# Rearranged low parts, tanh and mix buffers at the start of a last stage, and nine unread products on TensorE

**Profile.** How to read it: one execution, slowest core, us unless ns; L and a number is a source line. 1 busy time by engine, 2 the same in 40 slices (tenths; PEclk the granted TensorE clock), 3 DMA queues, 4 the chain that set the end, 5 groups by cost and what they waited for, 6 DMA issues and landing times.

```text
span 1319.4 us, 28363 instructions
## 1 busy us (share of the span) xinstructions
PE 1256.0 (95%) x10607; PEld 904.2 (69%) x10607; DVE 888.3 (67%) x1576; ACT 570.9 (43%) x1039; POOL 556.8 (42%) x459
## 2 busy tenths in 40 slices
PE   9999999999999978886999999999998999999998
PEld 7777677777777667621546766766775788887887
DVE  6985677777676556564547766676675977777762
ACT  4355345534442555453562443344336434333331
POOL 3313642553251200000339666965734544454540
PEclk9999999999999989999999999999998999999999
DMA  9875455235411768899993653464423111111100
GB/s 352 223 183 187 133 183 175 78 113 150 142 65 45 242 196 263 311 400 358 394 355 113 204 184 108 151 221 147 128 64 128 64 64 64 64 54 41 64 29 35
DMA packets 126503, 213.59 MB, mean 162 GB/s; under 512 B 27610, under 2 KB 49370, under 8 KB 122332
## 3 DMA queue, kind: packets, MB, share of 16 engines
q1 hardware_dynamic: 126427, 212.57, 48.0%
HBM read 129.92 MB, written 82.62 MB: 161 GB/s over the span
## 4 chain that ended last, share of the span: by engine, by line
PE 78%; DVE 9%; DMA 4%; issue 3%; ACT 2%; SPq 2%; POOL 1%; DVEq 0%; ACTq 0%; POOLq 0%
PE b L157 12%; PE b L158 11%; PE b L159 11%; PE b L1648 5%; PE b L1847 5%; PE b L1848 4%; PE b L1849 4%; PE b L1619 4%; PE b L1754 4%; PE b L1762 3%; PE b L2147 3%; PE b L2181 2%; PE b L2165 2%; PE b L1668 2%; DMA s_rp<-e_chosen 1%
## 5 line engine op out<-in xcount | busy, mean ns | idle before, releaser
L1176 ACT ACTIVATE a_pr<-b 120x512 f32<-120x512 f32 x252 | 130.1, 603 | 88.5 <-PE b L1648 88.5
L1382 DVE TENSOR_REDUCE a_mx<-b 128x4 f32<-128x480 f32 x256 | 151.9, 651 | 13.5 <-PE b L1619 13.3
L1056 POOL TENSOR_TENSOR a_rp<-a_rp,a_b2s 128x512 f32<-128x512 f32 x96 | 120.5, 1293 | 23.9 <-DMA a_rp<-s_rp 23.9
L1095 POOL TENSOR_TENSOR a_atl<-a_pvs,a_ath 128x512 fp32r<-128x512 f32 x64 | 81.3, 1307 | 79.2 <-ACT a_ath L1220 79.2
L1847 PE MATMUL b<-a_woh,a_ath 128*128 128x512 f32 x256 | 104.7, 409 | 3.1 <-POOL a_atl L1095 3.1
L157 PE MATMUL b<-a_xth,a_wqh 128*128 128x512 f32 x256 | 104.2, 407 | 0.7 <-DVE a_xtl L1357 0.3
L158 PE MATMUL b<-a_xtl,a_wqh 128*128 128x512 f32 x256 | 101.6, 397 | 0.0
L159 PE MATMUL b<-a_xth,a_wql 128*128 128x512 f32 x256 | 101.6, 397 | 0.0
L1848 PE MATMUL b<-a_wol,a_ath 128*128 128x512 f32 x256 | 101.4, 396 | 0.0
L1849 PE MATMUL b<-a_woh,a_atl 128*128 128x512 f32 x256 | 101.3, 396 | 0.0
L1527 DVE SCALAR_TENSOR_TENSOR a_x<-b,a_gate,a_x 128x512 f32<-128x512 f32 (+1 forms) x64 | 47.8, 747 | 69.5 <-PE b L1849 69.5
(11 more groups left out here) (252 smaller groups left out, 3142.6 us busy)
## 6 DMA issues: line engine op xcount, KB each, us to landing
a_rp<-s_rp SPq DMA_DIRECT2D x128, 256.0 KB, 4.6
s_x<-a_x SPq DMA_DIRECT2D x16, 1024.0 KB, 4.3
s_rp<-e_chosen SPq DMA_DIRECT2D x16, 1024.0 KB, 7.7
s_rp<-e_xc SPq DMA_DIRECT2D x16, 1024.0 KB, 8.6
e_w<-in_w SPq DMA_DIRECT2D x56, 256.0 KB, 4.8
a_xr<-in_x_t SPq DMA_DIRECT2D x8, 1024.0 KB, 6.5
a_x<-in_x SPq DMA_DIRECT2D x8, 1024.0 KB, 10.4
s_xn<-a_xn SPq DMA_DIRECT2D x8, 1024.0 KB, 4.7
```

The lines of the kernel that those rows point to most:

```text
L1056: pool.tensor_tensor(rp[:, t, a], rp[:, t, a], b2s[:, :], ALU.add).then_inc(rp_biased, 1)
L1095: pool.tensor_tensor(quarter(atl, q), quarter(pvs, q), f(quarter(ath, q)), ALU.subtract).then_inc(a_lo, 1)
L1176: act.activation(pr[:, h % RING, :], bank[k][0:S2, :], ACT.Exp, scale=SCALE)\
L1382: dve.tensor_reduce(mx[:, t, :, r], bank[k][:, 0:HJ * S2].rearrange("p (a s) -> p a s", a=HJ), AX.X, ALU.max).then_inc(free[k], 1)
```

**Old kernel.**

| what | us |
|---|---|
| median of 3 runs (1322.17 to 1325.87) | 1325.18 |
| the profiled execution's own time | 1321.2 |
| its span | 1319.4 |
| TensorE matmul busy | 1256.0 (95%) |
| VectorE busy | 888.3 (67%) |
| ScalarE busy | 570.9 (43%) |
| GpSimd busy | 556.8 (42%) |
| share of TensorE in the chain that ended last | 78% |
| from the start of one output product (1018.53) to that of the next (1018.77) | 0.24 |

**Task.**

```python
def L1_ffn(x, W_r, W_k, W_v, mu_r, mu_k):          # x already normalised
    x_prev = concatenate([zeros((B, 1, C)), x[:, :-1, :]], axis=1)
    xr = mu_r * x + (1.0 - mu_r) * x_prev
    xk = mu_k * x + (1.0 - mu_k) * x_prev
    r = sigmoid(einsum('btc,dc->btd', xr, W_r))
    k = einsum('btc,dc->btd', xk, W_k)
    return r * einsum('btc,dc->btd', square(relu(k)), W_v)

x = x + tanh(g_xattn[1]) * L1_xattn(layernorm(x), ctx, ctx, mask, ...)   # 16 heads, 120 keys, ctx @ Wo.T + bo
x = x + tanh(g_ffn[1]) * L1_ffn(layernorm(x), W_r, W_k, W_v, mu_r, mu_k)
```

**Modification.** In the attention's last turn ScalarE makes the high parts of weight 0 after the copies of the values' high parts, and TensorE makes nine products of the output weight with itself behind the spread, into the bank of the sums, where nothing reads them. The first mix of the stage uses all four mix buffers. In the first turn of the last stage, VectorE makes the low parts of weight 2 before the mixes for the next turn and not after them, and ScalarE takes each chunk of that mix behind one of the four tanh.

```diff
@@ attention, scalar, turn
             values(3)
-            if merge and last:
-                after[0].high_parts(act, 0)
...
             if merge and last:
                 after[0].tanh_gate(act)
+                after[0].high_parts(act, 0)
                 after[0].high_parts(act, 1)
                 after[0].mixes_high(act, 0, 1)
@@ attention, tensor, turn
             spread()
+            if merge and last_:
+                for _ in range(9):
+                    pe.matmul(bank["m"][:, :], woh[:, 0, 0:P], woh[:, 0, :], start=True, stop=True)
@@ feed_forward
+    def first_mix(j, a):
+        return isinstance(j, int) and j == 0 and a == 0
+
+    def mix_slot(j, a, c):
+        return mix[:, c // 2 if first_mix(j, a) else a, c % 2]
@@ mixes_low
-            pool.tensor_tensor(xm[a][1][:, c], mix[:, a, c % 2], f(xm[a][0][:, c]), ALU.subtract)\
+            pool.tensor_tensor(xm[a][1][:, c], mix_slot(j, a, c), f(xm[a][0][:, c]), ALU.subtract)\
@@ mixes_high
-            act.activation(xm[a][0][:, c], mix[:, a, c % 2], ACT.Copy).then_inc(mix_hi[a], 1)
+            act.activation(xm[a][0][:, c], mix_slot(j, a, c), ACT.Copy).then_inc(mix_hi[a], 1)
@@ mixes
-            if c >= 2:
+            if c >= 2 and not first_mix(j, a):
                 dve.wait_ge(mix_lo[a], C * j + c - 1)
-            dve.scalar_tensor_tensor(out=mix[:, a, c % 2], in0=dif[:, c], scalar=mu[:, a, c:c + 1],
+            if i is None and a == 1 and c < 2:
+                dve.wait_ge(mix_lo[0], 3 + c)
+            dve.scalar_tensor_tensor(out=mix_slot(j, a, c), in0=dif[:, c], scalar=mu[:, a, c:c + 1],
@@ feed_forward, scalar, turn
                 if isinstance(i, int) and i == 0:
                     high_parts(act, 2)
-                mixes_high(act, i + 1, 0, (0, 1))
+                else:
+                    mixes_high(act, i + 1, 0, (0, 1))
             for t in range(NT):
...
                 act.activation(th[:, t], bank[f"f_r{t % 2}"][:, :], ACT.Tanh, scale=0.5)\
                    .then_inc(free[f"f_r{t % 2}"], 1)
-                if not last_turn(i) and t < 2:
+                if isinstance(i, int) and i == 0:
+                    mixes_high(act, i + 1, 0, (t,))
+                elif not last_turn(i) and t < 2:
                     mixes_high(act, i + 1, 0, (2 + t,))
@@ feed_forward, vector, turn
             if not last_turn(i):
-                mixes(dve, steps, i, i + 1, 0)
                 if isinstance(i, int) and i == 0:
                     low_parts(dve, 2)
+                mixes(dve, steps, i, i + 1, 0)
```

**After the run.** Change in run time: -0.24%.

Over 20 runs each, the kernel went from a median of 1323.15 us to 1319.70 us; the ratio is 0.9976 with a 95% interval of 0.9964 to 0.9987, that is 1.7 to 4.8 us less. (The kernel before had 1325.18 in the three runs known ahead; its median over 20 is 2 us lower.) The profiled execution's span went from 1319.4 to 1315.5 us.

A forecast was written before the change was run, and what follows sets the result against it. TensorE was taken to bound the kernel, standing still twice at the seam and coming back slow. First seam 1.5, second 3.6 and tanh 0.4 made 5.5 us, to 1319.7 us; 8 in 10 between 1316.5 and 1323.0.

The forecast's parts named there:

- the 0.3% that was held likeliest: Whole kernel: faster by over 0.3% given chance 0.66, within 0.3% 0.31, slower 0.03.
- 1.9 of waiting: First turn of the last stage: TensorE's 1.9 us wait for weight 2's low parts goes, as they are made earlier.
- 0.4 of tanh: First turn of the last stage: tanh no longer queues behind two mix copies, worth perhaps 0.4 us.
- The turn's clock term: First tile after the wait for weight 2's low parts: some 1.7 us of lower clock goes.
- The earlier reciprocal: Attention's last spread: with four first-mix buffers, third mix, spread, normalisation and first output low part come some 0.7 us earlier.
- The nine products: Wait behind the last spread: nine products 0.44 us apart take 4.0, then real products run at 0.23; saves 0.6 us.
- VectorE's chain after it moves along: Behind the attention's output product: VectorE's output eviction, mix and low part come earlier too; first seam gains about 1.5 us.
- The risk that was named: Clock stays low over the nine, costing 1.1 us and more; tanh among late mixes delays second product's banks: 1327 us.
- Moving the high parts of weight 0 behind the normalisation: Attention's last turn: costs nothing, as the reader of these high parts starts at about 1017.

**Why the prediction was right in its time and in part wrong in its terms.**

The forecast was 1319.7 us, and 1319.70 was measured. That agreement owes something to luck: it was reckoned as 5.5 us off a median of 1325.18, and the kernel before has 1323.15 over 20 runs. The measured gain is 3.45 us by the medians (1.7 to 4.8 by the interval), below the 5.5, and, at 0.24%, below the 0.3% that was held likeliest. In what follows, a place with a plus sign is in microseconds from the start of VectorE's first mix in the attention's last turn, as the start of that turn differs by up to 8 us between executions.

**The main cause.** The gain comes from the first turn of the last stage: VectorE makes the low parts of the value weight before its four mixes for the next turn and not after them, and ScalarE makes the high part of each chunk of these mixes behind a tanh, where two of them stood ahead of the first tanh. So TensorE no longer stands 1.9 us for the low parts, nor 1.0 us in all for two tanh. With this rearrangement alone the kernel took 1319.11 us against 1323.63 (ratio 0.997, 0.9952 to 0.9988). The stretch from the turn's transposes to its fourth output eviction went from 29.65 to 25.54 us, the full change's 25.52. This step was forecast at 4.0 us (1.9 of waiting, 1.7 of lower clock, 0.4 of tanh) and measured 4.1. That the sum came so close is partly luck, as two terms cancel: the tanh waits were 1.0 us and not 0.4, and the later mixes make TensorE wait 0.8 us for VectorE's eviction of an output tile, for which the forecast had nothing.

**The turn's clock term is not steady.** The forecast had 1.7 us for a first tile of the value weight at the lower clock. The slow tile was there in both traces of the kernel before (29.65 and 29.63), but not in two kernels that kept the wait and had the nine products: 28.10 and 28.11. So the term is 1.5 us where the clock falls, and the turn's gain is 4.1 us there and 2.6 where it stays up. The forecast took it as certain from one trace. Whether the nine products keep the clock up there, four traces do not show.

**The earlier reciprocal held.** Four buffers for the first mix brought it from 8.60 to 7.97 us behind the first mix, 0.63 where 0.7 was forecast, and the spread and the first output product (14.99 to 14.29) with it. The third mix ran without its wait of 1.75 us and in 0.75 us for 1.67. But 2.0 us of that went to the fourth difference and the fourth mix, which took 1.78 and 1.65 us beside GpSimd's low parts, for 0.68 and 0.75 before.

**The nine products were reckoned at the wrong rate.** The forecast had them 0.44 apart and 4.0 us long. In the changed kernel they took 2.32 us and the clock stayed at 1.00 from the spread on, while in another execution they took 3.74 us (there GpSimd's low parts of weight 0, which come later, were left out). In the changed kernel without them TensorE waited 2.9 us for the first low part of the output and started at the lower clock. They brought the first eviction of the output 1.7 us forward (+19.08 to +17.39) where they ran fast, and 1.0 us (+18.04) where they ran slowly.

**The step that failed: "VectorE's chain after it moves along".** The forecast counted whatever TensorE won at the output product as won for the kernel, because the output's evictions, mixes and low parts on VectorE would come as much earlier. It had 0.7 us for the reciprocal and 0.6 for the nine products and called this 1.5 us, 0.2 more than the two give. The chain did not move along. VectorE's first eviction of the output came 2.3 us earlier, the transposes of the next batch element 0.58 us earlier; TensorE waits 1.28 us at them for 0.28 before. Between the two lies GpSimd's queue: four output low parts, four low parts of weight 0 (6.46 us, for 5.95 before), then the low parts of the mix, which begin at +24.28 for +24.43 before, 0.15 us earlier. VectorE waits 0.55 us for the first of these to have its buffer back. While the queue runs, three of VectorE's four mixes and two of its four low parts of a weight take 1.4 to 1.8 us each. With GpSimd's four subtractions for weight 0 left out, every mix took 0.74 and every low part 0.68 to 0.69, and the transposes came at +37.30 instead of +38.81, without a wait. The Trainium skill, in "SBUF — State Buffer", section "SBUF: two separate sides", says that a VectorE instruction with two SBUF inputs and a GpSimd instruction that reads SBUF exclude each other for a whole instruction. The trace agrees: a low part of VectorE took 0.69 us alone and 1.78 us beside GpSimd, which is 1.1 us more, where one such subtraction of GpSimd takes 1.3. VectorE's evictions of the output, with one of their two inputs from a TensorE bank, took 0.74 to 0.75 us in either kernel.

**The two parts do not add up.** From the first mix to the fourth output eviction of the last stage's first turn, the rearranged turn alone gave 3.75 us, the change at the attention's end alone 2.18, and both together 4.71. 1.5 us of the second number is the clock kept up over the 1.9 us wait in its one trace, and the turn's rearrangement removes that wait. By time, the attention's end alone was not told apart from nothing (ratio 0.9986, 0.9964 to 1.0008). The nine products alone gave 1.55 in one trace, all of it behind the transposes; on top of everything else they give 0.34. By time, the changed kernel without them took 1318.90 us (ratio to before 0.9961, 0.9934 to 0.9988) and with them 1319.70 (0.9976, 0.9964 to 0.9987), so no loss without them shows.

**Measured and local gain.** The traces give 4.7 us locally and the runs 3.45, with 4.7 still inside the interval. The start of the attention's last turn wandered from 995.6 to 1003.4 us over the eight traces, and beside such a spread these runs do not resolve a microsecond. How often the clock falls in the kernel before stays open.

**The risk that was named** (TensorE's clock staying down over the nine products, the tanh held up by late mixes, 1327 us) did not come in the time. The nine did run at the lower clock in one of four traces, that of the kernel with less work for GpSimd. The new order of the tanh cost nothing. Moving the high parts of weight 0 behind the normalisation did cost nothing, as forecast: ScalarE had begun them at 1014.23 and GpSimd came to them at 1017.51.

**What to carry to other kernels.**

When a wait of the bounding engine is shortened, look for what must be ready at its next rendezvous, and follow that chain over the other engines: here GpSimd's queue took back three quarters of what TensorE had won. A preparation step of another engine that the bounding engine needs in this turn belongs ahead of work that is only due in the next. Count a slow restart after a short wait as possible and not as certain, and look at more than one trace for it: after the 1.9 us wait here it came in two traces of four.

**What the runs showed of the hardware.**

The granted clock is not fixed by the waits. After the same wait of 2.6 us ahead of the spread, it fell within the spread in one trace of the kernel before (0.88 in the microsecond up to 1010.58) and just behind it in the other (0.61 in the microsecond from 1010). In the kernel with only the last stage's first turn rearranged it was still 1.00 a whole microsecond behind the spread, and with the nine products in that place it did not fall. With 2.0 us it fell as the spread began in one kernel (the spread took 1.12 us) and stayed up over it in three (0.67). With the nine products behind the spread it stayed at 1.00 in three of four traces; in the fourth the level of 1.2 GHz came among them and they took 3.74 us for 2.32. At the lower level products start 0.43 us apart and not 0.23; the first eight output products ran so in one trace of the kernel before and the first ten in the other, and from the first output product to the first eviction it took 4.7 and 5.05 us. The Trainium skill says in "TensorE: Matmul & The Clock Gate", section "What's actually happening", that how many products run slowly varies from run to run of one kernel. These two traces agree.
